# Key halves of the first layer's probabilities summed on GpSimd and VectorE, and the first stacks moved in two parts

### What does this kernel compute?

```python
q = jnp.einsum('oc,bct->bot', Wq, x) + bq[None, :, None]
k = jnp.einsum('oc,bct->bot', Wk, kv) + bk[None, :, None]
v = jnp.einsum('oc,bct->bot', Wv, kv) + bv[None, :, None]
...
attn = jnp.einsum('bhqd,bhdk->bhqk', q * scale, k)
attn = jnp.where(kv_mask[:, :, None, :], attn, -jnp.inf)
attn = jax.nn.softmax(attn, axis=-1)
mean = jnp.einsum('bhqk,bhkd->bhqd', attn, v)
ex2 = jnp.einsum('bhqk,bhkd->bhqd', attn, v * v)
std = jnp.sqrt(jax.nn.relu(ex2 - mean * mean))
```

### What does the change do?

The first layer's `probs` halves are now added as well. A step has two such additions of 128x512, each over two of the four tiles: in the first layer the first is done by GpSimd ("P") and the second by VectorE ("D"); in the fourth layer both stay on GpSimd. Part 1 of the first layer then has 8 instructions per step in place of 16. Its sums lie in two buffers that alternate. For unit 0 the stores to the bounce buffer and the moves into the stacks are each cut in two: the first 64 partitions, then the rest; scores of steps 0 to 3 wait for the first part alone. Four groups of four products of the identity with itself, 512 columns each, are put on TensorE before the first scores. The projections of K and Q of unit 1, formerly ahead of unit 0's first scores, now come after several of its steps, and so does the load of the weights `k1`. All times in `PLAN` and `EVENTS` are set anew, so that the order within later units shifts too.

```diff
-        self.halved = name == 3
+        self.halved = name in (0, 3)
...
-    0: dict(at=7.4838, lead=10.58, rows=1.69, attend=[5.4, 6.83], normal=[4.7879, 7.5842, 9.136]),
...
+    0: dict(at=47.0915, lead=10.4015, rows=1.6318, attend=[5.4, 6.7038], normal=[3.6732, 7.8536, 9.1832], halve=[-2.8352, 4.6], on="PD"),
...
-    (540.5155, "last_stats", 1, 0), (552.5859, "J", 9, "O1"), (553.2865, "last_stats", 1, 1), (569.1735, "last_apply", 1, 0),
-    (627.6333, "last_apply", 1, 1),
+    (-96.4962, "ctx_load", 0), (-88.5181, "split_ctx", 0), (-81.5318, "WL", "w0"), (-79.6044, "x", 0), (-74.6595, "norm_mask", 0),
+    (-74.5831, "WS", "w0", 1), (-65.3258, "warm", 0), (-53.1324, "mask_load", 0), (-47.108, "WS", "w0", 0), (-40.5044, "stacks", 0),
+    (-40.4897, "split_x", 0), (-38.165, "consts", 0), (-37.0711, "onehot", 0, 1), (-36.9711, "onehot", 0, 2), (-34.9189, "onehot", 0, 0),
+    (-34.1945, "onehot", 0, 3), (-34.1672, "J", 0, "K"), (-33.1857, "J", 0, "Q"), (-33.0574, "first_stack", "K"), (-32.957, "warm", 2),
+    (-32.5688, "first_stack", "Q"), (-32.5178, "mask", 0), (-32.1458, "store_rest", "K"), (-32.0007, "WS", "w0", 2),
+    (-31.319, "store_rest", "Q"), (-23.7469, "warm", 3), (-22.6426, "J", 0, "V"), (-22.4184, "onehot", 1, 0), (-20.9676, "stack", 0, "K"),
+    (-20.3325, "ones", 1), (-19.9543, "norm0", 0), (-19.8855, "stacks", 1), (-19.6949, "stack", 0, "Q"), (-16.8305, "warm", 1),
+    (-1.7638, "onehot", 1, 1), (4.0947, "onehot", 1, 2), (25.706, "J", 1, "K"), (25.8215, "x", 1), (27.9869, "J", 1, "Q"),
+    (30.2363, "onehot", 1, 3), (36.2507, "norm_sum", 0, 0), (40.2063, "ctx_load", 1), (40.266, "norm_sum", 0, 1), (41.6895, "WL", "k1"),
...
             if layer.halved:
-                put(p["at"] + 4 * s + p["halve"], ("B", u, s))
+                for half in range(2):
+                    put(p["at"] + 4 * s + p["halve"][half], ("B", u, s, half))
...
-    PS = pl.new("probs_halved", [P, 4, TOK], F32, xn_at)
+    PS = [pl.new(f"probs_halved{n}", [P, 4, TOK], F32, place) for n, place in enumerate((xn_at, as_at + 4096))]
...
-    def halved_probs(u):
-
-        return PS3 if u > FF_AFTER else PS
+    def halved_probs(u, s):
+
+        return PS3 if u > FF_AFTER else PS[steps[u, s] % 2]
+
+    def halves_free(u, s):
+
+        before = step_before.get((u, s))
+        if u <= FF_AFTER:
+            before = step_before.get(before)
+        return av_done, steps[before] + 1 if before in steps else 0
...
-                if j == 0 and s in {0: (0,), 3: (0, 1)}.get(layer.name, (0, 2)):
+                if j == 0 and s in {0: (0,) if u else (0, 4), 3: (0, 1)}.get(layer.name, (0, 2)):
...
                 elif layer.halved:
-                    pe.wait_ge(halved, halves[u, s] + 1)
+                    for half in range(2):
+                        who, n = halves[u, s, half]
+                        pe.wait_ge(halved[who], n + 1)
...
+                if u == 0 and s == 0:
+                    pe.wait_ge(first_moved["K"], 16 * 6)
+                    pe.wait_ge(first_moved["Q"], 16 * 3)
+                for job in {0: ("K", "Q") if u or s else (), 3: ("K0", "Q0") if s == 0 else ("Q1",)
+                            }.get(name, (f"K{half}", f"Q{half}")):
                     pe.wait_ge(*stack_moves(u, job))
...
+            def do_warm():
+
+                pe.wait_ge(identr_done, 1)
+                for _ in range(4):
+                    pe.matmul(OB[:, 0, :], IDR[:, :], IDR[:, :].unsqueeze(1).to_broadcast([P, 4, P]), start=True, stop=True)
+
             for op in script:
-                if op[0] == "S":
+                if op[0] == "warm":
+                    do_warm()
+                elif op[0] == "S":
...
-                    if before in halves:
+                    if before in halved_steps:
                         act.wait_ge(values_done, steps[u, s] - 1)
-                        act.wait_ge(halved, halves[before] + 1)
+                        for half in range(2):
+                            who, n = halves[before + (half,)]
+                            act.wait_ge(halved[who], n + 1)
...
+            def do_halve(u, s, half):
+
+                c = 2 * half
+                dve.wait_ge(act_done, banks["T", u, s, c + 1] + 1)
+                wait(dve, *halves_free(u, s))
+                if u > FF_AFTER and s == 0:
+                    for b in range(2):
+                        dve.wait_ge(proj_done[b], 10)
+                probs = PR[:, steps[u, s] % 2]
+                dve.tensor_tensor(halved_probs(u, s)[:, c:c + 2, :], probs[:, c:c + 2, 0:TOK], probs[:, c:c + 2, TOK:2 * TOK],
+                                  ALU.add).then_inc(halved["D"], 1)
+
...
-            def do_halve(u, s):
-
-                n = halves[u, s]
-                pool.wait_ge(act_done, banks["T", u, s, 1] + 1)
-                if n:
-                    pool.wait_ge(av_done, steps[step_before[u, s]] + 1)
+            def do_halve(u, s, half):
+
+                c = 2 * half
+                pool.wait_ge(act_done, banks["T", u, s, c + 1] + 1)
+                wait(pool, *halves_free(u, s))
                 if u > FF_AFTER and s == 0:
                     for b in range(2):
                         pool.wait_ge(proj_done[b], 10)
                 probs = PR[:, steps[u, s] % 2]
-                for c in (0, 2):
-                    if c:
-                        pool.wait_ge(act_done, banks["T", u, s, 3] + 1)
-                    last = pool.tensor_tensor(halved_probs(u)[:, c:c + 2, :], probs[:, c:c + 2, 0:TOK],
-                                              probs[:, c:c + 2, TOK:2 * TOK], ALU.add)
-                last.then_inc(halved, 1)
+                pool.tensor_tensor(halved_probs(u, s)[:, c:c + 2, :], probs[:, c:c + 2, 0:TOK], probs[:, c:c + 2, TOK:2 * TOK],
+                                  ALU.add).then_inc(halved["P"], 1)
...
+                    sp.dma_start(tile[:, 0:64, :].rearrange("h p n -> p h n"),
+                                 f32(NAT[0:64, slot, :, :])).then_inc(first_stored[job], 16)
+                    return
                 sp.dma_start(tile[:, :, 0:width].rearrange("h p n -> p h n"),
                              f32(NAT[:, slot, :, 0:width])).then_inc(nat_stored[slot], 16)
...
+            def do_store_rest(job):
+
+                slot = nat_slot[0, job]
+                sp.wait_ge(*lows(0, job))
+                sp.dma_start(bounce(0, job)[0][:, 64:P, :].rearrange("h p n -> p h n"),
+                             f32(NAT[64:P, slot, :, :])).then_inc(nat_stored[slot], 16)
+
...
+                pairs, moved = (slice(0, 2), first_moved[job]) if first else (slice(0 if u else 2, 4), nat_moved[job, par])
+                if first:
+                    sp.wait_ge(first_stored[job], 16)
+                else:
+                    sp.wait_ge(nat_stored[slot], stored_before[u, job] + 16)
...
                             rows = slice(32 * quad + 16 * half, 32 * quad + 16 * half + 16)
                             if name == 0:
                                 dst = KS[rows, par, :, :].rearrange("p (r f c) n -> p f r (c n)", r=4, f=2)[:, half]
-                                sp.dma_start(f32(dst), heads[half]).then_inc(nat_moved[job, par], 16)
+                                sp.dma_start(f32(dst[:, pairs]), heads[half, :, pairs]).then_inc(moved, 16)
...
+                    sp.dma_start(f32(dst[:, pairs]), tile[part].rearrange("(r p) n -> p r n", p=32)[:, pairs]
+                                 ).then_inc(moved, 16)
...
```

More of the change, by code:

```diff
@@ new lines @@
+    1: dict(at=82.0271, lead=10.3969, rows=0.2725, attend=[6.6041, 6.6051], normal=[2.3098, 2.3676, 3.7127], halve=[1.1766, 4.7985], on="PD"),
+    2: dict(at=114.4391, lead=9.9339, rows=1.1779, attend=[5.6585, 7.9872], normal=[4.1031, 6.6958, 7.1511], halve=[2.3498, 4.8639], on="PD"),
+    3: dict(at=148.6015, lead=11.04, rows=2.1552, attend=[5.3901, 7.44], normal=[4.3605, 4.8423, 7.0529], halve=[3.0637, 4.0783], on="PD"),
+    4: dict(at=182.4764, lead=5.7708, rows=1.1761, attend=[6.0031, 6.0041], normal=[2.8215, 3.7152, 4.0513]),
@@ new lines @@
+    5: dict(at=261.2578, lead=8.147, rows=1.8426, attend=[5.6114, 5.6124], normal=[1.3545, 4.4262, 4.6815]),
+    6: dict(at=282.4501, lead=5.9634, rows=1.6319, attend=[9.1285, 9.1295], normal=[7.4314, 10.2959, 10.5465]),
+    7: dict(at=325.9939, lead=7.5854, rows=0.64, attend=[3.9433, 5.5387], normal=[0.9609, 1.9321, 4.0757]),
+    8: dict(at=517.0749, lead=6.5919, rows=1.5368, attend=[6.4961, 6.4971], normal=[3.5431, 4.9841, 5.8584], halve=[1.496, 2.1296], on="PP", fill=(1, 3)),
+    9: dict(at=548.9732, lead=5.6455, rows=0.9864, attend=[6.689, 6.69], normal=[2.8007, 3.2317, 9.0425], halve=[1.9346, 3.1534], on="PP", fill=(1, 3)),
@@ L114 @@
 }
 EVENTS = [
[L118 to L129, removed]
[5 rows of a table removed]
@@ L135 @@
-    (99.1801, "norm_sum", 1, 1), (103.6587, "WS", "q1", 2), (104.7418, "norm_sum", 1, 2), (106.6588, "norm_sum", 1, 3),
[43 rows of a table removed]
```

(81 more changed lines are left out.)

### What did one profiled run look like?

How to read it: one execution, slowest core, us unless ns; L and a number is a source line. 1 busy time by engine, 2 the same in 40 slices (tenths; PEclk the granted TensorE clock), 3 DMA queues, 4 the chain that set the end, 5 groups by cost and what they waited for, 6 DMA issues and landing times.

```text
span 622.0 us, 12034 instructions; the slowest of 8 cores (613.8 to 622.0 us)
## 1 busy us (share of the span) xinstructions
PE 571.5 (92%) x4600; PEld 436.5 (70%) x4600; DVE 359.1 (58%) x846; ACT 359.2 (58%) x647; POOL 291.7 (47%) x269
## 2 busy tenths in 40 slices
PE   3699999999999998989998989999999979999994
PEld 2555656576677666778886666899998967777763
DVE  3176676676674354245365478753853247666877
ACT  5545567577866577546635736563433437775670
POOL 4710244265255116895413663543942124784463
PEclk9659999999999999999996999999999979999998
DMA  6893126029223534784666485062422322600001
GB/s 131 183 262 99 42 77 146 18 86 177 67 82 95 141 76 150 238 212 149 172 170 197 122 199 173 22 179 69 152 69 60 111 59 104 150 22 1 1 18 51
DMA packets 36760, 70.50 MB, mean 113 GB/s; under 512 B 6764, under 2 KB 8640, under 8 KB 35424
## 3 DMA queue, kind: packets, MB, share of 16 engines
q1 hardware_dynamic: 34544, 57.94, 35.5%
q10 hardware_dynamic: 2160, 11.80, 5.6%
HBM read 51.22 MB, written 16.25 MB: 108 GB/s over the span
## 4 chain that ended last, share of the span: by engine, by line
PE 68%; ACT 9%; DMA 8%; POOL 7%; issue 3%; DVE 2%; SPq 2%; DVEq 0%; ACTq 0%
PE jobs L292 18%; PE attended L719 14%; PE scores_t L686 9%; PE scores L640 8%; PE scores_t L292 7%; PE scores L292 4%; PE attended L292 4%; ACT probs L897 3%; DMA weights_a_raw<-w_wq 3%; PE scores_t L681 2%; PE scores_t L659 2%; DMA key_stack<-bounce 2%; DMA query_stack<-bounce 1%; DVE minus_max L1115 1%; DMA mask_bytes<-key_mask 1%
## 5 line engine op out<-in xcount | busy, mean ns | idle before, releaser
L897 ACT ACTIVATE probs<-scores_t 128x512 f32<-128x512 f32 x256 | 146.3, 599 | 90.0 <-PE scores_t L686 84.4
L1115 DVE TENSOR_REDUCE minus_max<-scores 128x1 fp32r<-128x512 f32 (+1 forms) x192 | 126.9, 686 | 89.3 <-PE scores L640 88.5
L640 PE MATMUL scores<-key_stack,query_stack 97*128 97x512 f32 (+2 forms) x384 | 113.4, 356 | 7.4 <-DVE minus_max L1115 3.7
L686 PE MATMUL scores_t<-query_stack,key_stack 101*128 101x256 f32 (+1 forms) x512 | 111.7, 304 | 6.6 <-ACT probs L897 3.9
L686 PEld LDWEIGHTS scores_t<-query_stack,key_stack 101*128 101x128 f32 (+1 forms) x512 | 87.9, 194 | 42.3 <-ACT probs L897 14.9
L640 PEld LDWEIGHTS scores<-key_stack,query_stack 97*128 97x128 f32 (+1 forms) x384 | 66.6, 198 | 29.7 <-DVE minus_max L1115 15.9
L719 PE MATMUL attended<-probs,values 128*32 128x256 f32 x1024 | 69.6, 390 | 2.8 <-ACT probs L897 2.5
L1105 DVE CUSTOM_DVE_ANT_0 scores<-scores,mask_clamped 128x256 f32<-128x256 f32 x128 | 51.5, 449 | 28.8 <-PE scores L640 28.3
L1399 POOL TENSOR_TENSOR natural<-natural 128x512 fp32r<-128x512 f32 (+1 forms) x28 | 35.1, 1253 | 59.4 <-ACT natural L960 43.9
L1414 POOL TENSOR_TENSOR probs_halved<-probs 128x512 f32<-128x512 f32 x32 | 41.2, 1296 | 31.3 <-PE attended L719 21.4
L719 PE MATMUL attended<-probs,ones 128*32 128x256 f32 x768 | 52.0, 389 | 0.0
(11 more groups left out here) (186 smaller groups left out, 1016.6 us busy)
## 6 DMA issues: line engine op xcount, KB each, us to landing
bounce<-natural SPq DMA_DIRECT2D x28, 512.0 KB, 3.6
query_stack<-bounce SPq DMA_DIRECT2D x48, 256.0 KB, 5.1
key_stack<-bounce SPq DMA_DIRECT2D x24, 256.0 KB, 5.4
ff_chunk_raw<-w_fc SPq DMA_DIRECT2D x16, 256.0 KB, 3.5
ff_chunk_raw<-w_proj SPq DMA_DIRECT2D x16, 256.0 KB, 3.4
key_stack<-bounce SPq DMA_DIRECT2D x24, 128.0 KB, 4.7
ctx_raw<-ctx SPq DMA_DIRECT2D x4, 512.0 KB, 4.7
weights_b_raw<-w_wk ACTq DMA_DIRECT2D x2, 1024.0 KB, 6.4
```

The costliest lines, as they stand in the source:

```text
L640: last = pe.matmul(SB[:, n % 2, i * layer.keys:(i + 1) * layer.keys], stack_q(u, depth, qt, q0 + i * P, P), keys, start=True, stop=True)
L686: last = pe.matmul(bank[:, kk * TOK:(kk + 1) * TOK], KS[0:layer.depth, par, blk, (k % 2) * P:(k % 2 + 1) * P], stack_q(u, layer.depth, qt, ...
L897: act.activation(PR[:, steps[u, s] % 2, j, :], AB[:, v % 2, :], ACT.Exp, scale=layer.scale).then_inc(act_done, 1)
L1115: dve.tensor_reduce(dst, src, AX.X, ALU.max, negate=True).then_inc(maxima_done, 1)
```

### What were the times without the change?

| | |
|---|---|
| median of 3 runs | 625.53 us (625.46 to 629.28) |
| profiled execution | 624.0 us |
| its span, slowest core (7) | 622.0 us (others 613.8 to 620.6) |
| PE busy | 571.5 us (92%) |
| DVE busy | 359.1 us (58%) |
| ACT busy | 359.2 us (58%) |
| POOL (GpSimd) busy | 291.7 us (47%) |
| chain that ended last | PE 68%, ACT 9%, DMA 8%, POOL 7% |

### What was predicted before the run?

The prediction took TensorE to bound the first layer, where the change acts. From 625.5 us it took 12 for spared products, 4 for earlier scores and 1 for the clock: 608.5 us, range 600 to 619 us.

### Did it help?

Run time went up by 2.6%.

| | kernel before | changed kernel |
|---|---|---|
| median of 4 runs | 626.57 us (625.46 to 629.28) | 642.79 us (641.83 to 645.01) |
| ratio, 95% interval | | 1.0257 (1.0212 to 1.0303) |
| PE busy | 571.5 us | 572.9 us |
| DVE busy | 359.1 us | 386.0 us |
| POOL busy | 291.7 us | 335.5 us |

The change makes the kernel slower by 2.6%, about 16 us. 608.5 us had been forecast, with a range of 600 to 619 us.

The account below looks back on a forecast made before the run.

Parts of the forecast that it names:

- the new order of later units: Order of the script in later units: with the last layer, counted as nothing, 0 us.
- TensorE is the bound in the first layer, and 12 of 16 us spared reach the end: First layer: TensorE, busy 19.55 of 20 us, sheds 256 instructions, 16 us; 12 us counted as reaching the end.
- VectorE and GpSimd have room for the additions: First layer: 32 additions each; VectorE goes from 13.4 to about 17 us in 20, close but below TensorE.
- The rival, VectorE's additions ahead of the maxima, near 636 us: First layer: 32 additions delay maxima releasing scores, 31 us against 21 gained; chance of slower by over 1%: 0.06.
- The first scores 4 us earlier: At the start: half the bytes, and no weights beside them, bring the first scores some 4 us earlier.
- The clock in the first gap, 1 us: Before the first scores, granted clock 0.59: identity products raise it, so a few products are shorter, for 1 us.

### Why was the prediction wrong?

**The main cause.** In the changed kernel it was the new order of the script that cost the time. Two places of it, mended one by one and together with all else of the change kept, give back 2.3 of the 2.6%:

- ScalarE's square root of the first pair of units comes one exponential too early. A score product then waits 3.75 us, and the granted clock falls to 0.66 in the window from 100 to 120 us. Moving this one event back by one exponential brought 635.6 us, ratio 1.0108 to the kernel before, where the changed kernel had 1.0257.
- In the feed-forward block VectorE's conversions of weights are no longer far enough ahead of TensorE when GpSimd's bias slows them. TensorE waits 3.6 us for them, where it never did before. With the order of before from that block on, the kernel took 638.5 us, ratio 1.0155.

With both mended it took 630.4 us, ratio 1.0026 (0.9992 to 1.0060). The step that failed in the prediction is thus the one that counts the new order of later units as nothing: in these two places it cost 2.3%, some 14.5 us. It was read as a bystander of the change, although the diff rewrites every time in the script.

These two places are not all that the new order costs, and their price hangs together with the halving (the addition of the two key halves of the probabilities, which spares TensorE half of its products with ones). With the new order and the first layer's 16 old products per step the kernel took 643.4 us, ratio 1.0229 (1.0183 to 1.0276); with both places mended there too, it still took 637.0 us, ratio 1.0114 (1.0049 to 1.0179). So without the halving the two places are worth 1.2%, and another 1.1% of the order's cost stays, although its start is 2.0 us earlier. In the trace that loss lies in the first layer, 6.7 us of it between steps 8 and 18. No run took it apart. The new order was made for fewer products and may suit the old ones badly.

**TensorE is the bound in the first layer, and 12 of 16 us spared reach the end.** The count was right: 256 instructions fewer, 16 to 17 us of TensorE's work. What reaches the end was not. With both places of the new order mended, the halving brought 6.5 us (637.0 us without it, 630.4 with it). With the new order as it came it brought nothing (ratios 1.0229 without it, 1.0257 with it), and alone in the order of before it cost 1.6% (640.0 us, ratio 1.0162, 1.0096 to 1.0228). So the busy share of 98% did not mean that TensorE alone set the pace: the other engines' turns are fitted into its work, and an added instruction on them shows.

**VectorE and GpSimd have room for the additions.** Their busy time grew by 27 and 44 us as 32 additions each would have it, and VectorE's mean of 0.895 us is below the 0.983 us that was allowed. The step missed what they do to the order on their engines. In the order of before, additions whose sums TensorE did not read made the kernel 1.2% slower (637.2 us, ratio 1.0120, 1.0088 to 1.0153), with TensorE waiting for maxima. With the sums waited for and TensorE's work kept the same by products of zeros, the loss was 1.6% (639.5 us, 1.0092 to 1.0226), and with the products spared it was 1.6% as well. That the wait for the sums makes up the difference of 0.4% is not shown, as the intervals overlap. Nor is it the clock that costs the time: the granted clock from 60 to 200 us was 0.87 to 0.95 on the eight cores with the products spared and 0.96 to 0.99 with the zeros, and the time was the same.

**The rival, VectorE's additions ahead of the maxima, near 636 us.** It named the right sign and part of the mechanism. But its price of 31 us for 32 additions is not what was measured (7.5 us by the ratio 1.0120 where TensorE does not read the sums), and it isn't what made the changed kernel slow. Its sum also took the full 16 us for the halving where the forecast took 12. Putting these additions on GpSimd is no remedy: that took 666.4 us, with TensorE waiting up to 4.7 us for a sum.

**The first scores 4 us earlier.** Right in kind, too large: the first exponential starts 2.5 us earlier (35.2 in place of 37.8 us, median of 8 cores). The transfers' halves and the removal of two projections from before the scores weren't told apart.

**The clock in the first gap, 1 us.** The gain is not shown. The granted clock from 20 to 40 us is 0.67 to 0.75 on the eight cores with the change and 0.59 to 0.67 without it, so it rose, but TensorE's work in that window differs too, and no run took the identity products away alone.

What stays open: with both places mended the changed kernel starts 2.4 us earlier than the one before and yet ends 0.26% behind it, within the interval. Its trace loses 6.5 us between steps 15 and 45, in small pieces that no run took apart. And the additions' places within the order of before were taken over from the new one, so another placement there might cost less than 1.6%.

### What carries over to other kernels?

Where all engines follow one scripted order, a change of the order is a change in its own right: run the new order with the old work, and the old order with the new work, before crediting or blaming either. Here the two hang together: the same mends were worth twice as much with the new work as with the old. In a trace, compare the start of the same instruction step by step across the two kernels; lag that comes in jumps is an order fault and can be mended one event at a time. Before a ScalarE function that needs another table, see that TensorE has a few us of work ahead of its next product that waits for ScalarE.

### What did the runs show of the hardware?

**When VectorE and GpSimd both read two SBUF operands, the one that begins second waits for the first.** An addition of 128x512 f32 takes VectorE 0.67 to 0.70 us where GpSimd is idle as it begins. On the eight cores of the changed kernel, 93 such additions of the first layer began while GpSimd still had 0.1 us or more of a two-operand instruction to run. Each ended 0.55 us (0.545 to 0.555) behind the end of that instruction, and so took up to 1.78 us. The 40 of these GpSimd instructions that were additions of `probs` kept their 1.27 to 1.30 us. Where GpSimd's addition began second it took up to 1.77 us. Beside GpSimd's MEMSET of `query_stack`, which reads nothing, 16 additions on VectorE took 0.67 to 0.68 us. Tile view of the changed kernel, core 4:

```profile
L1456 POOL TENSOR_TENSOR probs_halved<-probs x32: 1271/1285/1759, 38.3 to 226.6; 128x512 f32<-128x512 f32 x32
L1157 DVE TENSOR_TENSOR probs_halved<-probs x32: 672/684/1764, 41.3 to 230.2; 128x512 f32<-128x512 f32 x32
```

The conversions of weights, alike in shape, reach 2.89 us beside GpSimd's bias of 128x1024. The maxima, whose one operand lies in PSUM, keep their mean (683 ns after, 686 before). The Trainium skill, page "SBUF — State Buffer", section "Who interferes with whom", says that a VectorE instruction with two SBUF inputs contends with a GpSimd instruction that reads SBUF; the traces agree.

**A change of ScalarE's table costs 1.30 us.** The square root's load starts at 97.12 us, 0.02 us after the function before it ended, takes 1.28 us, and its function starts at 98.42. The Trainium skill, page "ScalarE: Activation LUTs", section "What ACT_TABLE_LOAD costs", has 1283 ns for the load, which agrees, and a drain of about 1380 ns beside it, which does not appear between these rows.

**A wait of a few us can cost TensorE twice.** In the changed kernel, after 3.6 to 4.7 us of waiting on six cores, the 24 products behind it took 5.2 us at the lower clock level (granted clock 0.50 on core 4) in place of the 2.8 us of the kernel before. After 2.2 and 2.3 us on the other two they took 3.4 and 3.8 us. After 1.8 us, on the eight cores of the new order without the halving, they took 2.8 to 4.3 us. Yet a higher granted clock bought with idle work (0.98 in place of 0.87) brought no time.
